# Graph network, first layer: two tiles per segment-sum accumulation, one-hot products side by side, index copy earlier in the step, accumulator cleared elsewhere

## The edit

The accumulator's memset goes from VectorE (edge stage) to GpSimd (node stage). VectorE makes its first two selections before the tables, and the segment-end work of the second layer is done in step 0. Both one-hot products of B are issued ahead of the wait for the gather. A segment sum accumulates two tiles in one PSUM bank, and `add` takes the pair, in odd steps only, between the two halves of `add_bias`. The copy of the indices of tile t+4 stands right behind `low_part`. The test that selects the path also asks that a pair of tiles spans fewer than 128 nodes.

```diff
@@ -152,6 +152,7 @@
         tiles_le = sb("tiles_le", [P, NB])
         flag = sb("flag", [P, NB])
         rcp = sb("rcp", [P, NB])
+        agg = sb("agg_sum", [P, (NB + 1) * W2])
         end_f = sb("end_f", [P, NB + 2])
         idx = sb("idx", [P, 2], I32)
 
@@ -220,6 +222,7 @@
                     ("L0_gnn_bm2", bm2), ("L0_gnn_bn1", bn1), ("L1_gnn_b1", b1))]
                 for out, in_ in weights:
                     pool.dma_start(out, in_).then_inc(s_w, 16)
+                pool.memset(agg[:, :], 0.0)
                 pool.wait_ge(s_mask, 2)
                 pool.dma_start(keep_t.rearrange("(p c) -> p c", p=P), keep[:, :]).then_inc(s_mask_st, 16)
                 pool.dma_start(pen_t.rearrange("(p c) -> p c", p=P), pen[:, :]).then_inc(s_mask_st, 16)
@@ -369,8 +372,14 @@
                 dve.wait_ge(s_span, 5)
                 dve.tensor_scalar(late_f[:, :], latest[:, :], 0.0, None, ALU.max).then_inc(s_span, 1)
                 dve.tensor_scalar(too_wide[:, :], widest[:, :], float(WIN), None, ALU.is_ge).then_inc(s_span, 1)
-                dve.wait_ge(s_span, 7)
-                dve.tensor_tensor(late[:, :], late_f[:, :], too_wide[:, :], ALU.max)
+                dve.tensor_tensor(pairs[:, :], tile_last_f[:, 1:TILES:2], first_f[:, 0:TILES:2], ALU.subtract).then_inc(s_span, 1)
+                dve.wait_ge(s_span, 8)
+                dve.reduce_max(pair_widest[:, :], pairs[:, :], mybir.AxisListType.X).then_inc(s_span, 1)
+                dve.tensor_tensor(late_f[:, :], late_f[:, :], too_wide[:, :], ALU.max).then_inc(s_span, 1)
+                dve.wait_ge(s_span, 10)
+                dve.tensor_scalar(pair_wide[:, :], pair_widest[:, :], float(P), None, ALU.is_ge).then_inc(s_span, 1)
+                dve.wait_ge(s_span, 11)
+                dve.tensor_tensor(late[:, :], late_f[:, :], pair_wide[:, :], ALU.max)
 
                 dve.wait_ge(s_w, 16 * 17)
                 dve.tensor_copy(wm2_hi[:, :, :], wm2[:, :, :]).then_inc(s_wm2, 1)
@@ -380,7 +389,6 @@
 
 
 
-        agg = sb("agg_sum", [P, (NB + 1) * W2])
         degree = sb("degree", [P, NB])
         with ExitStack() as sx:
             def tmp(name, shape, dt=F32):
@@ -629,10 +637,11 @@
                     q = s % 2
                     pe.wait_ge(s_sel, t + 1)
                     pe.wait_ge(s_win[s], (t - s) * 8 + 32)
-                    pe.wait_ge(s_g[s], (t - s) * 16 + 64)
                     for h in range(2):
                         at_least(pe, s_lo, 2 * t - 4 + h + 1)
                         pe.matmul(pre[q][h][:, :], win[:, s, P * h:P * h + P], sel[:, q, :], start=True, stop=False)
+                    pe.wait_ge(s_g[s], (t - s) * 16 + 64)
+                    for h in range(2):
                         turned(pre[q], ga, s, h, False, True).then_inc(s_pre, 1)
 
                 def layer2_short(t, s):
@@ -651,14 +660,16 @@
                                                  stop=(jj == 1 and k == 1))
                         last.then_inc(s_u, 1)
 
-                def segment_sum(t, s):
-                    q = s % 2
+                def segment_sum(t, r, s):
+
+                    q, out = s % 2, seg_ps[s // 2]
                     pe.wait_ge(s_mlo, t + 1)
                     pe.wait_ge(s_pick, t + 1)
-                    at_least(pe, s_add, 2 * t - 2)
+                    at_least(pe, s_add, 2 * r - 2)
                     for j in range(G):
-                        pe.matmul(seg_ps[q][:, 0:W2], pick0[:, q, j, :], m_hi[:, q, j, :], start=(j == 0), stop=False)
-                        last = pe.matmul(seg_ps[q][:, 0:H], pick0[:, q, j, :], m_lo[:, q, j, :], start=False, stop=(j == G - 1))
+                        pe.matmul(out[:, 0:W2], pick0[:, q, j, :], m_hi[:, q, j, :], start=(q == 0 and j == 0), stop=False)
+                        last = pe.matmul(out[:, 0:H], pick0[:, q, j, :], m_lo[:, q, j, :], start=False,
+                                         stop=(q == 1 and j == G - 1))
                     last.then_inc(s_seg, 1)
 
                 def short():
@@ -682,9 +693,9 @@
                                 pe.wait_ge(s_rank, 3)
                             layer2_short(t, s)
                             if not (isinstance(t, int) and t == 0):
-                                segment_sum(t - 1, (s - 1) % U)
+                                segment_sum(t - 1, 2 * i + (s - 1) // 2, (s - 1) % U)
                     over(pe, body, IT)
-                    segment_sum(TILES - 1, U - 1)
+                    segment_sum(TILES - 1, TILES // 2 - 1, U - 1)
                 either(pe, short, long)
 
             @block.scalar
@@ -845,12 +856,11 @@
                         dve.scalar_tensor_tensor(h1_lo[:, q, h, :], pre[q][h][:, :], 0.0, h1_hi[:, q, h, :].bitcast(F32),
                                                  ALU.max, ALU.subtract).then_inc(s_lo, 1)
 
-                def add_bias(t):
+                def add_bias(t, c):
 
                     at_least(dve, s_mlo, t)
-                    for c in range(2):
-                        dve.wait_ge(s_u, 2 * t + c + 1)
-                        dve.tensor_tensor(biased[:, c, :], u_ps[c][:, :], bias[:, :], ALU.add).then_inc(s_biased, 1)
+                    dve.wait_ge(s_u, 2 * t + c + 1)
+                    dve.tensor_tensor(biased[:, c, :], u_ps[c][:, :], bias[:, :], ALU.add).then_inc(s_biased, 1)
 
                 def message_low(t, s):
                     q = s % 2
@@ -858,15 +868,16 @@
                     dve.scalar_tensor_tensor(m_lo[:, q, :, :], biased[:, :, :].rearrange("p c (j f) -> p (c j) f", f=H), 0.0,
                                              m_hi[:, q, :, 0:H].bitcast(F32), ALU.max, ALU.subtract).then_inc(s_mlo, 1)
 
-                def add(t, s):
-
+                def add(r, p):
+
+                    t = 2 * r
                     b = dve.value_load(block_i[0:1, t:t + 1] if isinstance(t, int) else block_i[0:1, bass.ds(t, 1)],
                                        min_val=0, max_val=NB - 1)
-                    dve.wait_ge(s_seg, t + 1)
-                    at_least(dve, s_add, 2 * t)
+                    dve.wait_ge(s_seg, t + 2)
+                    at_least(dve, s_add, t)
                     for part, mask in enumerate((in_low, in_next)):
                         here = agg[:, bass.ds(b * W2 + part * W2, W2)]
-                        dve.scalar_tensor_tensor(here, seg_ps[s % 2][:, 0:W2], col(mask, t), here,
+                        dve.scalar_tensor_tensor(here, seg_ps[p][:, 0:W2], col(mask, t), here,
                                                  ALU.mult, ALU.add).then_inc(s_add, 1)
 
                 def tables():
@@ -874,7 +885,6 @@
                     dve.tensor_scalar(slot_i[:, :], dst[:, :], P - 1, None, ALU.bitwise_and).then_inc(s_const, 1)
                     dve.memset(m_hi[:, :, :, H:H + 1].bitcast(F32), 1.0)
                     dve.memset(m_hi[:, :, :, H + 1:W2].bitcast(F32), 0.0).then_inc(s_const, 1)
-                    dve.memset(agg[:, :], 0.0)
                     dve.wait_ge(s_lanes, 2)
                     dve.tensor_copy(lane[:, :], lane_i[:, :])
                     dve.tensor_copy(nth[:, :], nth_i[:, :])
@@ -929,10 +939,9 @@
                 def short():
                     for s in range(U):
                         dve.tensor_copy(ia[:, s, :], src[:, G * s:G * s + G]).then_inc(s_idx, 1)
-                    tables()
-                    segment_ends()
                     selection(0, 0, 0)
                     selection(0, 1, 1)
+                    tables()
                     low_part(0, 0)
                     dve.wait_ge(s_bias, 2)
 
@@ -941,21 +950,23 @@
                             t = i * U + s
                             if not ends(i, s, 1):
                                 low_part(t + 1, (s + 1) % U)
+                                if not ends(i, s, U):
+                                    dve.tensor_scalar(ia[:, s, :], src[:, bass.ds((i * U + U + s) * G, G)], 1.0, None,
+                                                      ALU.mult).then_inc(s_idx, 1)
+                            if isinstance(t, int) and t == 0:
+                                segment_ends()
                             if isinstance(t, int) and t == 1:
                                 segment_ranks()
                             if not ends(i, s, 2):
                                 selection(i + (s + 2) // U, t + 2, (s + 2) % U)
-                            add_bias(t)
-                            if not (isinstance(t, int) and t < 2):
-                                add(t - 2, (s - 2) % U)
+                            add_bias(t, 0)
+                            if s % 2 == 1 and not (isinstance(t, int) and t < 3):
+                                add(2 * i + (s - 3) // 2, s // 2 ^ 1)
+                            add_bias(t, 1)
                             message_low(t, s)
-                            if not ends(i, s, U):
-                                dve.tensor_scalar(ia[:, s, :], src[:, bass.ds((i * U + U + s) * G, G)], 1.0, None,
```

(7 more changed lines are left out.)

## The program it belongs to

```python
row, col = edge_index                       # source, destination
msg_in = concatenate([x[row], x[col]], -1)  # 100000 x 256
h = relu(msg_in @ Wm1 + bm1)                # hidden 256
h = relu(h @ Wm2 + bm2)
messages = h @ Wm3 + bm3
agg = segment_sum(messages, col) / clip(count, 1)
x = layernorm(x + x + relu(concat([x, agg]) @ Wn1 + bn1) @ Wn2 + bn2)
# second layer: a segment_max over messages, then two products
```

## Baseline

| what | before |
|---|---|
| time, median of 3 | 2401.08 us |
| profiled execution: its time, its span | 2401.3 us, 2399.4 us |
| TensorE busy, share of the span | 2126.0 us, 89% |
| VectorE busy | 1634.6 us, 68% |
| ScalarE busy | 1075.7 us, 45% |
| GpSimd busy | 1639.9 us, 68% |
| 600 to 800 us: TensorE, VectorE, ScalarE, GpSimd busy | 187.88, 177.23, 142.84, 153.70 us |
| 600 to 800 us: granted TensorE clock | 1.00 |

### Its profile

How to read it: one execution, slowest core, us unless ns; L and a number is a source line. 1 busy time by engine, 2 the same in 40 slices (tenths; PEclk the granted TensorE clock), 3 DMA queues, 4 the chain that set the end, 5 groups by cost and what they waited for, 6 DMA issues and landing times. The chain is left out here.

```text
span 2399.4 us, 52396 instructions
## 1 busy us (share of the span) xinstructions
PE 2126.0 (89%) x13420; PEld 1923.1 (80%) x13420; DVE 1634.6 (68%) x3504; ACT 1075.7 (45%) x2562; POOL 1639.9 (68%) x1603
## 2 busy tenths in 40 slices
PE   7499999999999999999989969988989987988986
PEld 5388888888888888888889958877877776877875
DVE  5688888888888888888876644444444444544444
ACT  5367777677777777677757611111111111111111
POOL 2477777777777777777730067777777777777774
PEclk8799999999999999999999955555565556556566
DMA  9644444444445444444432223333333333333332
GB/s 308 228 129 142 135 139 131 137 139 134 142 134 141 137 137 135 138 137 139 136 90 76 78 76 83 82 83 82 83 82 83 84 81 83 84 81 83 83 83 50
DMA packets 204428, 276.51 MB, mean 115 GB/s; under 512 B 42716, under 2 KB 158334, under 8 KB 204372
## 3 DMA queue, kind: packets, MB, share of 16 engines
q0 software_dynamic: 64160, 158.63, 23.3%
q1 hardware_dynamic: 140212, 117.23, 17.1%
HBM read 247.73 MB, written 27.96 MB: 115 GB/s over the span
## 5 line engine op out<-in xcount | busy, mean ns | idle before, releaser
L477 POOL DMA_INDIRECT ga<-a_t,ia x784 | 876.9, 1118 | 265.1 <-issue 246.5
L1270 POOL DMA_INDIRECT gp<-p_t,ia x784 | 746.3, 952 | 399.2 <-issue 215.3
L1465 ACT COPY rowed<-psum 128x512 f32<-128x512 f32 x196 | 114.9, 586 | 860.4 <-PE psum L1377 860.4
L648 PE MATMUL psum<-wm_hi,h_hi 128*128 128x256 f32 x1568 | 455.4, 290 | 1.5 <-DVE end_at L926 1.5
L650 PE MATMUL psum<-wm_hi,h_lo 128*128 128x256 f32 x1568 | 438.5, 280 | 0.0
L649 PE MATMUL psum<-wm_lo,h_hi 128*128 128x256 f32 x1568 | 437.3, 279 | 0.0
L738 ACT ACTIVATE m_hi<-biased 128x512 fp32r<-128x512 f32 x392 | 247.3, 632 | 314.9 <-DVE biased L853 313.7
L1514 DVE TENSOR_TENSOR_SCAN sc<-pen,sc,psum 128x512 f32<-128x512 bf16 x196 | 250.7, 1279 | 201.3 <-PE psum L1368 199.7
L1386 PEld LDWEIGHTS psum<-pick,rowed 128*128 128x128 f32 x1568 | 338.5, 317 | 1.0 <-DVE pick L1522 0.7
L1386 PE MATMUL psum<-pick,rowed 128*128 128x64 f32 x1568 | 336.0, 392 | 0.3 <-issue 0.3
L1368 PE MATMUL psum<-diag,gp 128*128 128x128 f32 x784 | 203.2, 409 | 125.6 <-DMA gp<-p_t,ia 125.5
(11 more groups left out here) (177 smaller groups left out, 3370.2 us busy)
## 6 DMA issues: line engine op xcount, KB each, us to landing
rel<-rel_t SPq DMA_DIRECT2D x196, 128.0 KB, 3.1
win<-bb_t SPq DMA_DIRECT2D x392, 64.0 KB
pen<-pen_t SPq DMA_DIRECT2D x196, 128.0 KB, 3.0
bb_t<-bb_s SPq DMA_DIRECT2D x10, 1280.0 KB, 6.6
ga<-a_t,ia POOLq DMA_INDIRECT x784
gp<-p_t,ia POOLq DMA_INDIRECT x784
a_t<-a_s SPq DMA_DIRECT2D x10, 640.0 KB, 5.2
xb<-in_x SPq DMA_DIRECT2D x10, 320.0 KB, 6.6
```

The lines of the kernel that those rows point to most:

```text
L477: pool.indirect_dma_start(ga[:, s, j, :], None, a_t, bass.IndirectOffsetOnAxis(ap=ia[:, s, j:j + 1], axis=0)).then_inc(s_g[s], 16)
L648: pe.matmul(out, h1_hi[:, q, k, here], wm2_hi[:, k, :], start=(jj == 0 and k == 0), stop=False)
L1270: pool.indirect_dma_start(gp[:, s, j, :], None, p_t, bass.IndirectOffsetOnAxis(ap=ia[:, s, j:j + 1], axis=0)).then_inc(s_g[s], 16)
```

## Forecast, written ahead of the run

TensorE's work, 5.36 us per tile in the first layer's edge loop, was taken as the bound; 2401 us less 55 us there and 8 us at the start gave 2338 us. Forecast 2340 us, range 2322 to 2372 us.

## Measured

About level: a run takes 0.4% more time than it did.

The changed kernel takes 2407.93 us (median of 7 runs, 2403.5 to 2409.59), the kernel before 2398.25 us (7 runs, 2394.72 to 2402.5): ratio 1.004, 95% interval 1.003 to 1.0051. It is slower by 0.4%, where 2.5% less had been forecast.

What follows compares the result with a forecast made beforehand.

Steps and rivals of the forecast that it cites:

- TensorE waits for the gather 0.35 us per tile, and most of that goes: First layer's edge loop: TensorE's idle time before the one-hot products shrinks by 0.24 to 0.35 us on 194 tiles, some 55 us.
- the sum: Whole kernel: 2401 us less 55 us in the edge loop and 8 us at the start gives 2338 us.
- One of two additions goes, 0.62 us of VectorE per tile: First layer's edge loop: one of two 1.24 us accumulator additions goes, loosening VectorE's tie to the gather by 0.62 us per tile.
- TensorE's own work, put at 5.36 us per tile, stops the gain: First layer's edge loop: TensorE's unchanged work, 5.71 - 0.35 = 5.36 us per tile, is the floor limiting the gain.
- the gather's ring: First layer's edge loop: GpSimd, needing about 5.0 us alone, is held to VectorE's rhythm, and that rhythm to the gather.
- The start gains 8 us: Before the loop: memset and tables leave the first selection's path; TensorE and gathers get about one tile ahead, 8 us.
- GpSimd's memset: Node stage: the accumulator's memset, moved to GpSimd, should hide there; no size given.
- The strongest way to slower: Edge loop: VectorE's m_lo stretches two gathers per tile, GpSimd needs about 5.9 us, kernel near 2430 us; slower 0.04.
- The earlier index copy and the side-by-side products: Edge loop: index copy comes earlier, both one-hot products start before the gather lands; two of three loosenings, not sized separately.

## Looking back

### Why the prediction was wrong

The main cause: the halved accumulator addition was put between the two halves of the bias addition, and there it lengthens a ring, the closed chain of operations and waits from one tile to the next: VectorE low part, index copy, selection, both bias halves, ScalarE high part of the messages, four distance operations, first ReLU, and VectorE's low part again. That ring takes 5.43 us in steps without the addition and 6.1 to 6.2 us in steps with it, 5.79 us on average over 186 tiles, where the kernel before took 5.73 us. With the addition moved behind both halves and nothing else, the changed kernel took 2336.9 us instead of 2407.9 us and the turns were 5.3 to 5.46 us, 5.42 us on average.

Point by point:

- **TensorE waits for the gather 0.35 us per tile, and most of that goes.** The wait for the gather did go: 22.6 us between 600 and 1000 us before, no such wait in the same stretch after. The earlier index copy did that and not the side-by-side products: with the copy alone put back, TensorE waited 19.6 us for gathers again before the weight loads of its transposes; with the products' order alone put back, it waited for none. The time did not come back, because TensorE now waited for VectorE's selection (28.9 us of 30.3 us idle before the one-hot products). With the addition behind both bias halves the kernel took 2336.9 us, near the 2340 us forecast, at 5.42 us per tile. That is luck in part and does not confirm the sum: the pace there was set by the ring through ScalarE (VectorE still waited in every turn for the first ReLU), and not by TensorE's work.
- **One of two additions goes, 0.62 us of VectorE per tile.** This is the step that failed. It counted the addition as work, and not its place. Before, the two operations of 0.48 us stood in every step behind the bias halves, beside ScalarE's high part of the messages and its distances; after, they stood in every second step, but in front of the second high part, and made the odd turns 0.7 us longer than the even ones in the mean (6.16 us against 5.44 us). VectorE's busy time fell from 1634.6 us to 1547.9 us and the kernel became slower.
- **TensorE's own work, put at 5.36 us per tile, stops the gain.** This step failed with the one before. Only TensorE, GpSimd and the gather's ring were considered; the ring through ScalarE was not, since ScalarE was busy only 142.84 of 200 us. It was close already: in the changed kernel with the index copy back at the end of the step, the steps without an addition between the halves take 5.3 us, and the turn before was 5.7 us. With ScalarE's first ReLU issued ahead of the distances and the addition left in its costly place, the kernel took 2304.3 us, turns averaged 5.24 us, and TensorE was busy 198.99 of 200 us. So the bound of 5.36 us was too high as well: it took off only the 24.2 us of idle time in front of the one-hot products' matmuls, where the weight loads of the same products had stood idle for 37.8 us, 0.54 us per tile.
- **The start gains 8 us.** Mis-sized: the start of the low part of the messages came 2.64 us earlier in tile 1 and 1.57 us earlier in tile 10; the third selection came 2.05 us earlier (118.09 to 116.04 us). The node stage's end and the index copies came 1.8 us later (86.74 to 88.55 us), and the inputs of the segment ends landed 5 us later (105.8 to 111.0 us), with the DMA engines busy 0.76 instead of 0.53 of 80 to 110 us. GpSimd's memset (15.41 to 26.50 us) hid on GpSimd, which waited 4.79 us for VectorE behind it; but VectorE's node-stage work, 0.44 us late at 13.61 us, was 1.16 us late at 30.91 us, half a microsecond of it in one cast that ran 1.06 us instead of 0.56 us beside the end of the memset. Whether the memset did that was not isolated.
- **The strongest way to slower: VectorE's m_lo (the low part of the messages) stretches two gathers per tile, GpSimd then needs 5.9 us.** It did not happen. The mean gather fell from 1.106 to 1.060 us, and 62 of 276 gathers started inside m_lo, after 68 of 281; the kernel became slower by another way, which the prediction did not name. The sum was off too: four gathers of 0.95 us, four gaps of 0.30 us and two stretches of 0.6 to 0.7 us are 6.2 to 6.4 us. And each stretched gather ended 0.8 us or more after m_lo, so a second one of the same tile could not start inside it.
- **The earlier index copy and the side-by-side products.** With the copy alone put back the kernel took 2403.0 us, with the products' order alone put back 2408.8 us, against 2407.9 us: neither is the cause. The changed kernel with the addition behind both halves beats the kernel before by 62.6 us (2336.93 us against 2399.55 us). How these divide among paired sums, earlier copy and side-by-side products was not measured. The kernel before with ScalarE's order alone changed was not run, nor the better place of the addition together with the first ReLU ahead of the distances.

The strictly serial issue that makes the distances part of the ring is what the Trainium skill states in Perfetto Trace Analysis, section "Tensor Engine Instruction (MATMUL, LD_WEIGHTS)": the exec queues of ScalarE, VectorE and GpSimd are strict FIFO. The trace agrees: in the changed kernel ScalarE's first ReLU starts at 645.23 us, with the end of the distances (644.06 to 645.32 us) and 1.11 us after the transposes that it waits for had ended (644.12 us); issued ahead of the distances, it starts at 646.74 us, with the end of ScalarE's high part of the messages (645.60 to 646.83 us).

### What to carry to other kernels

An instruction taken off a busy engine is worth what it weighs in the ring that sets the pace, and one that stays costs by its place: put side work where the engine waits anyway (here the 0.70 us in which VectorE waits for the high part of the messages), and not between two operations of which the second releases another engine in that ring. Before a gain is booked up to the next bound, walk every cycle of the loop over all engines in program order, also through engines with idle time; here ScalarE, busy 71% of the time, closed a ring some 0.4 us shorter than the turn, because work that needed nothing stood ahead of work that was waited for. Strict alternation of turn lengths that matches a piece of work done in every second step points at that piece; moving that piece alone is the test.

### What the runs showed of the hardware

A gather issued by GpSimd is held up by VectorE's m_lo, the operation that reads two tensors from SBUF in every tile: one that starts well inside m_lo takes up to 2.0 us instead of 0.95 us and ends 0.82 us after it, in the kernel before (m_lo ends 649.55 us, gather 650.37 us) as in the changed one (651.63 us, 652.45 us). In the kernel before all 68 gathers of 600 to 1000 us that start inside m_lo end 0.81 to 0.83 us after it, and the 213 others take 1.00 us at most. Not every gather is held, however: with the first ReLU issued ahead of the distances, 38 of the 92 gathers that start inside m_lo between 600 and 1000 us started at most 0.03 us behind its start, took 0.95 us and ended before it. Why those are spared stays open. The Trainium skill states such a conflict in SBUF — State Buffer, section "Who interferes with whom": a VectorE instruction with two SBUF inputs contends with a GpSimd instruction that reads SBUF. The trace agrees for the gathers that are held, with these numbers; that it is the gather's own reading that is held up was not tested.

The first gather of the kernel before was issued at 87.83 us and took 14.48 us; VectorE's memset of the accumulator (90.31 to 101.33 us) lay inside it. With the memset on GpSimd in the node stage, where it took 11.09 us, as long as on VectorE, the first gather took 1.03 us. This was seen once and not isolated, and the gather had begun 2.48 us before the memset, longer than a gather takes otherwise, so the memset need not be all of it.
